# Delta layer on one core: the projection of the next keys ahead of the first cross product of the solve in TensorE's order

**Profiler page.** One profiled execution on the slowest core, in us unless ns is written; L12 is line 12 of the kernel. 1 busy time (PEld: TensorE's weight loads), 2 busy tenths in 40 slices (PEclk: granted clock), 3 DMA queues, 4 the chain that ended last, 5 costly groups with the idle time before them and its releaser, 6 DMA issues. The chain is left out here.

```text
span 3274.2 us, 75243 instructions
## 1 busy us (share of the span) xinstructions
PE 2920.0 (89%) x32152; PEld 1862.0 (57%) x32152; DVE 1661.4 (51%) x3756; ACT 1152.2 (35%) x1955; POOL 422.3 (13%) x269
## 2 busy tenths in 40 slices
PE   5999899899988629997999999999999999999548
PEld 3766767676767527775444454444544454445536
DVE  3656666665656412222566545655466545654401
ACT  2332323232322101101455534554355534553111
POOL 1232222222222241111000000000000000000041
PEclk9999999999999659998999999999999999999569
DMA  5233232323232522213000001000100000000523
GB/s 168 47 53 51 51 58 44 56 46 59 43 59 40 183 90 77 85 48 111 2 1 1 1 1 39 1 1 1 39 1 1 1 1 26 1 1 10 188 71 108
DMA packets 371966, 152.61 MB, mean 47 GB/s; under 512 B 285018, under 2 KB 359749, under 8 KB 371633
## 3 DMA queue, kind: packets, MB, share of 16 engines
q1 hardware_dynamic: 344882, 103.12, 14.2%
q10 hardware_dynamic: 20992, 33.56, 3.0%
q0 software_dynamic: 5760, 11.12, 1.0%
HBM read 88.04 MB, written 63.67 MB: 46 GB/s over the span
## 5 line engine op out<-in xcount | busy, mean ns | idle before, releaser
L1198 ACT ACTIVATE at_E<-at_ring,at_ntop 128x1024 f32<-128x1024 f32 x512 | 570.2, 1114 | 726.4 <-DVE at_ntop L1261 726.4
L1261 DVE TENSOR_REDUCE at_ntop<-at_ring 128x1 f32<-128x1024 f32 x512 | 602.9, 1219 | 238.5 <-PE at_ring L1368 238.5
L1368 PE MATMUL at_ring<-at_Q,at_K 64*128 64x512 f32 x2048 | 510.3, 617 | 5.0 <-ACT at_E L1198 2.6
L1398 PE MATMUL at_mix<-at_E,at_Vs 128*64 128x512 f32 x2048 | 495.9, 605 | 0.1
L1368 PEld LDWEIGHTS at_ring<-at_Q,at_K 64*128 64x128 f32 x2048 | 176.7, 186 | 333.2 <-issue 148.8
L1398 PEld LDWEIGHTS at_mix<-at_E,at_Vs 128*64 128x64 f32 x2048 | 124.1, 136 | 184.0 <-issue 156.8
L458 DVE TENSOR_TENSOR dl_part<-dl_TB,dl_blk 128x1 f32<-128x1 f32 (+14 forms) x480 | 148.9, 310 | 133.6 <-DMA dl_blk<-dl_g_blocks 123.5
L1040 PE MATMUL m_bank<-m_w,m_hid 128*128 128x256 f32 (+1 forms) x896 | 198.4, 380 | 0.7 <-DVE m_hid L950 0.7
L1268 DVE RECIPROCAL at_rsum<-at_esum 128x2 f32<-128x2 f32 x256 | 42.1, 165 | 301.4 <-ACT at_E L1198 301.4
L355 ACT ACTIVATE dl_sq<-dl_low 128x1024 f32<-128x1024 f32 x32 | 32.7, 1023 | 422.4 <-PE dl_low L544 422.4
L1022 PE MATMUL m_bank<-m_rowsT,m_w 128*128 128x320 f32 (+1 forms) x768 | 179.6, 395 | 0.9 <-DVE m_rowsT L935 0.9
(11 more groups left out here) (169 smaller groups left out, 4036.3 us busy)
## 6 DMA issues: line engine op xcount, KB each, us to landing
dl_g_blocks<-dl_G SPq DMA_DIRECT2D x64, 256.0 KB, 4.0
m_w<-L_ffn_W ACTq DMA_DIRECT2D x16, 1024.0 KB, 7.7
m_w<-L_ffn_w ACTq DMA_DIRECT2D x16, 1024.0 KB, 7.9
dl_t_blocks<-dl_TB SPq DMA_DIRECT2D x32, 256.0 KB, 2.5
m_x_all<-x SPq DMA_DIRECT2D x16, 512.0 KB, 8.3
slots<-dl_empty SPq DMA_DIRECT2D x25, 260.0 KB, 9.7
m_rows<-slots SPq DMA_DIRECT2D x8, 650.0 KB, 4.2
dl_x_ln<-L_attn_x SPq DMA_DIRECT2D x64, 64.0 KB, 3.8
```

The costliest lines, as they stand in the source:

```text
L1198: act.activation(E[:, i], ring[(2 * g + h) % 3][:].rearrange("p i s -> p (i s)"), ACT.Exp, bias=ntop[:, i:i + 1], accum_out=esum[:, i:i + ...
L1261: dve.tensor_reduce(ntop[:, i:i + 1], ring[(2 * g + h) % 3][:].rearrange("p i s -> p (i s)"), AX.X, ALU.max, negate=True).then_inc(ntop_ok, 1)
L1368: last = pe.matmul(ring[(2 * g + h) % 3][:, q], K[HEAD[h], n % 2, t * P:(t + 1) * P], Q[HEAD[h], n % 2, q * 512:(q + 1) * 512], start=True ...
L1398: last = pe.matmul(mix[HEAD[h], q], Vs[:, i], E[:, i, q * 512:(q + 1) * 512], start=(t == 0), stop=(t == TB - 1))
```

**Starting point.**

- time before, median of 3 (lowest to highest): 3269.46 us (3265.29 to 3274.08)
- the profiled execution: its time / its span: 3275.95 us / 3274.2 us
- mean granted TensorE clock over the span: 0.943 of full speed
- TensorE (PE) busy: 2920.0 us, 89%
- VectorE (DVE) busy: 1661.4 us, 51%
- ScalarE (ACT) busy: 1152.2 us, 35%
- GpSimd (POOL) busy: 422.3 us, 13%
- 300 to 400 us of the span, in the delta layer: PE, DVE, ACT, POOL busy: 90.76, 60.53, 34.80, 26.35 us; clock 1.00
- 500 to 600 us, likewise: 90.90, 61.62, 32.24, 25.12 us; clock 0.97

**Task.**

```python
Q = (x @ Wq).reshape(B, T, H, D); K = (x @ Wk).reshape(B, T, H, D); V = (x @ Wv).reshape(B, T, H, D)
beta = sigmoid(x @ Wbeta + b_beta)
K = K / maximum(norm(K, axis=-1, keepdims=True), EPS)
def step(W, inp):                       # one token, all heads
    q_t, k_t, v_t, b_t = inp
    err = v_t - einsum('bhij,bhj->bhi', W, k_t)
    W_new = W + b_t[..., None, None] * einsum('bhi,bhj->bhij', err, k_t)
    return W_new, einsum('bhij,bhj->bhi', W_new, q_t)
out = O.reshape(B, T, H * D) @ Wout     # O: the outputs of the scan over T
```

**Patch.** Two neighbouring entries of TensorE's list trade places. Until now each step ran `gram`, `values`, `cross`, `keys`, `recall`, ...; with the change it runs `gram`, `values`, `keys`, `cross`, `recall`, .... No instruction, wait, buffer or transfer is added or taken away, and the lists of the other engines stay.

```diff
@@ -645,7 +645,7 @@
             pe.wait_ge(weights, ALL_WEIGHTS)
             pe.wait_ge(state0, 3 + SUB)
-            steps([(gram, 1), (values, 2), (cross, 2), (keys, 0), (recall, 2), (inverse, 2), (queries, 0), (first, 2),
+            steps([(gram, 1), (values, 2), (keys, 0), (cross, 2), (recall, 2), (inverse, 2), (queries, 0), (first, 2),
                    (turn_keys, 0), (turn_x, -1), (second, 2), (answer_state, 2), (solve, 2), (project, 3), (rates, -1),
                    (answer_new, 2), (new_state, 2)])
```

**Outcome.** Change in run time: +0.61%.

The changed kernel takes 3287.45 us (median of 7, 3283.3 to 3296.69) against 3266.31 us for the kernel before (median of 7, 3263.43 to 3274.08): a ratio of 1.0061, 95% interval 1.0048 to 1.0073, slower by about 20 us. Its profiled execution took 3283.37 us with a span of 3281.6 us, near the lower end of its runs, while the profiled execution before, 3275.95 us, was above the median of its own; so the two traces lie only 7.4 us apart, and they are read here step by step. In them the delta layer's last VectorE instruction ends at 1095.99 us before and at 1105.23 us after: the delta layer alone is 9.2 us longer.

The account below looks back on a forecast made before the run. TensorE looked like the limit in the delta layer, but each step starts from VectorE's DMA through DRAM; steps of 33.0 us against 32.4, 30 of them, give +18 us less overlaps: 3284 us, range 3254 to 3302.

Parts of the forecast that it names:

- the wait for the inverses would vanish and bring nothing: Delta layer: TensorE's wait for GpSimd's inverses, 2.1 us a step, goes; the naive 64 us gain is not expected.
- the idle would be about 2.7 us at once: TensorE before the turned keys: it gets there sooner and waits some 2.7 us at once for VectorE's keys.
- the clock would fall behind it: Behind TensorE's wait for keys: a fall to the half level now hits turned keys, second product and solve.
- six in ten: Delta layer steps: estimated share with a clock fall in the new order, from six counted among thirteen before.
- the prediction took 1.7 us: Keys to VectorE's rates: a fall costs its full 1.7 us, as the projection takes 5.40 us against 3.70.
- 33.0 and 32.4: Delta layer step: 32.0 + 0.6 x 1.7 = 33.0 us with the change, against 32.4 us before.
- its 32.0 us for a step without a fall: Delta layer: average step without a fall, 32.0 us, against 32.9 us for steps with one.
- the 3.5 us taken off for overlaps: Whole kernel: 30 longer steps give +18 us, less some for overlaps, giving 3284 us.
- TensorE and not VectorE sets the stretch from keys to rates: Keys to rates: 9.6 us in which VectorE itself waits for TensorE, so falls there are paid in full.
- The strongest case for the other side: Clock hardly falls behind the new wait: steps take 32.0 us, 0.4 to 0.5 us less; 3256 us.

**Why the prediction was right.**

The main cause of the 20 us or so that the kernel lost: the change gathers TensorE's idle time in one wait for VectorE's keys, the clock falls during it in about half of the steps, and the work behind that wait, at 1.2 GHz, is the work that each step waits for. A fall is a drop of TensorE's granted clock from 1.00 to 0.50, from 2.4 to 1.2 GHz. "Keys to rates" is, within one step, the stretch from VectorE's normalised keys to its start on the rates (beta). With two extra matmuls, 1.98 us of unused work, put into that wait, none of 28 steps had a fall and the changed kernel took 3272.35 us, a ratio of 0.9997 (0.9987 to 1.0008) to the kernel before, where without them it is 1.0061 (1.0048 to 1.0073). The same work in the old order made that kernel slower, 1.0100 (1.0080 to 1.0119).

Point by point:

- That the wait for the inverses would vanish and bring nothing. Right. TensorE's waits for GpSimd's inverses (55.5 us) and for VectorE's keys (12.1 us) before add up to 67.6 us between 150 and 1000 us; its waits for the keys (56.7 us) and for VectorE's X, made from the cross product, (10.8 us) after add up to 67.5 us. The saving of 2.1 us a step, 64 us in all, that the vanished wait suggests, does not exist, because from the rates over the transfers through DRAM to the first column of VectorE's substitution a step takes 16.50 us before and 16.43 us after. VectorE waits longer for the cross product, which now comes later, and as much less for the blocks from DRAM behind it.
- That the idle would be about 2.7 us at once. Somewhat too much, and not one size: the mean is 56.7 / 25 = 2.3 us, and the waits run from 0.8 to 4.0 us.
- That the clock would fall behind it. Right. In a step with a wait of 3.25 us the granted clock was 0.51 already in the last 1.37 us of the wait and 0.50 in the first 3.17 us of work. The Trainium skill, "TensorE: Matmul & The Clock Gate", Part 1, has two levels for this clock, half rate when the engine has been idle and full rate when it has been busy. The trace agrees on the levels: the second product takes 1.99 us at 0.50 and 1.16 us at 1.00. The prediction had the fall hit the turned keys, the second product and the solve. In this step it hit the turned keys (1.97 us instead of 1.09), the second product and the answers from the state behind it (2.61 us instead of 1.97), but not the solve, whose main row takes 1.1 us as it does without a fall.
- How often: 13 steps of 27, where six in ten had been estimated. That is the term that was off most. Before, it was 12 steps of 28, behind the wait for the inverses. The number of falls hardly changed; their place did. That more steps than before would have one, as the idle would be as long or longer, did not come true.
- What one costs: the prediction took 1.7 us. From keys to rates a step with a fall takes 11.01 us and one without 9.39 us, 1.62 us more. In the old place, in the projection, a fall cost 10.06 - 9.45 = 0.61 us, since a wait for the keys behind the projection took up the rest. With the two extra matmuls in the old order that wait was used up, and there a fall cost 11.91 - 10.12 = 1.79 us. The sum follows: 9.39 + 13/27 x 1.62 = 10.17 us after, 9.45 + 12/28 x 0.61 = 9.71 us before, 0.46 us more in each step. The means of the periods, 32.93 and 32.49 us, differ by 0.44; the prediction had 33.0 and 32.4. That its 33.0 came so near was luck in part: six falls in ten were too many (0.48 measured, worth 0.2 us), and its 32.0 us for a step without a fall was too little (32.19 measured), and the two cancel. Thirty steps of 0.44 us are 13 us. In the two traces the delta layer is 9.2 us longer, the whole execution 7.4 us, and the medians are 21 us apart, so the rest of the 21 us is not split up here by cause; the extra matmuls take back all of it.
- The forecast time. 3284 us lies 14.5 us above the 3269.46 us from which it was reckoned; the measured change is 21 us, from 3266.31 to 3287.45 us. The size was underrated by about a third, no run shows the 3.5 us taken off for overlaps, and the lower starting point hides part of the miss in the time itself.
- That TensorE and not VectorE sets the stretch from keys to rates. Right. With 1.9 us of VectorE's work in it left out, the time stayed (ratio 1.0068, 1.0048 to 1.0088), and VectorE's wait for the rates' product rose from 5.2 to 54.1 us.
- The strongest case for the other side, 3256 us if the clock hardly fell, did not come to a test as such. The nearest run is the changed kernel with the two extra matmuls, where no step had a fall: it ties with the kernel before, but it bears the extra work and comes late for the keys in some steps, 9.69 us instead of 9.39 from keys to rates. The changed kernel's 14 steps without a fall last 32.19 us, the 16 without one before 32.21 us, so the traces give no sign that the new order is faster once falls are left out of both. Whether the changed order without any fall and without extra work would win stays open.

**What to carry to other kernels.**

Before an instruction group is moved in front of a wait, ask what comes behind the next wait in the same loop: where another engine or a transfer sets the period, the idle time only travels, and what counts is whether it lands ahead of work with slack or ahead of work that the loop waits for. Read TensorE's idle with the granted clock beside it: here a fall behind a gap of some 3 us cost 1.6 us on top of the gap where the loop waited for the work behind it, and 0.6 us where that work had slack. A few matmuls of unused work in such a gap are a cheap test of that cause, and they need a control in the old order.

**What the runs showed of the hardware.**

The falls came behind waits well short of the longest. In the kernel before, a projection of over 5 us, slowed by a fall, followed a wait of 2.07 us (at 295 us), and one of 3.70 us, at full clock, a wait of 2.87 us (at 328 us). In the old order with the two extra matmuls a projection took 5.40 us behind a wait of 1.72 us (at 639 us). In the changed kernel the second product took 1.99 us behind 2.89 us of waiting (at 306 us) and 1.16 us behind the same 2.89 us (at 573 us). So the length of a wait alone does not tell whether a fall follows: of a kernel's steps one can say only what share had one.

GpSimd's level masks and VectorE's first column meet more often in the changed kernel. The two rows of one such meeting (timeline of the changed kernel):

```profile
528.20 4.68 POOL L304 TENSOR_TENSOR dl_B<-dl_G,dl_cst 128x1024 f32<-128x1024 f32 x2
...
531.85 1.05 DVE L458 TENSOR_TENSOR dl_part<-dl_TB,dl_blk 128x1 f32<-128x1 f32 x1 [2.34 <-DMA dl_blk<-dl_g_blocks]
```

The column of one element per partition takes 1.05 us and ends just after GpSimd does, at 532.90 against 532.88 us; without GpSimd beside it, it takes 0.16 us. The Trainium skill, "GPSIMD Engine Reference", section 8, states that GpSimd shares its interfaces to SBUF with VectorE and that they contend when a VectorE instruction has two SBUF inputs, as this one has. The trace agrees in this row. This column takes over 0.2 us in 11 of the 32 steps before and in 21 of 32 after; its mean is 0.36 us before and 0.54 us after. With the two extra matmuls in the changed order it is 0.36 us again, in 14 steps over 0.2 us, so that run alone does not rule the meeting out as a cause. Its size does: the stretch from the first column to the next keys, in which it lies, grew by only 0.04 us of the 0.44 us by which a step grew.
